# Causal attention on eight cores: score steps and their sums issued in pairs behind the maxima

## The chip, the cores and the metric

The kernel runs on all eight cores of one Trainium2 chip, two dies of four cores. Every core runs the same program on its own 256 of the 2048 rows. The metric is the device time in microseconds of the slowest core.

## The reference, cut to what matters

One macaron layer: half a feed-forward block, causal attention with 16 heads of 16 columns, half a feed-forward block.

```python
x = x + 0.5 * ffn(layernorm(x))
# attention, on layernorm(x), heads split, b = 1, s = 2048, HEAD_DIM = 16
scores = einsum('bhqd,bhkd->bhqk', Q, K) / sqrt(HEAD_DIM)
scores = where(causal, scores, -inf)
attn = softmax(scores, axis=-1)
out = einsum('bhqk,bhkd->bhqd', attn, V)
x = x + out @ Wo.T
x = x + 0.5 * ffn(layernorm(x))
```

## The kernel before

Each core makes the first feed-forward block, keys and values of all 2048 rows, and the queries, the attention and the last block of its own 256 rows (two tiles t of 128). Keys are kept as three bfloat16 parts each, stacked along the 128 partitions; further rows of the stack bring in the negative maximum of each query, so that a score step gives scores less their maxima.

The order of the whole program is one list, `ORDER`, made by `make_order`. Each engine walks through this list and issues its own part of every event; no engine changes the order. Within `make_order` the helper `score(n)` advances the attention by n steps. There are 96 steps (t, g, kt): t is the tile of queries, g one of four groups of four heads, kt a block of 128 keys. For t = 0 each group has 8 steps (steps 0 to 31), for t = 1 it has 16 (steps 32 to 95). The last 8 steps of each group are diagonal: a mask is added by a matmul of its own, and with growing kt fewer queries take part.

A step consists of three parts on two engines:

- `s` (score): TensorE multiplies keys and queries of four heads, four bfloat16 matmuls that use the whole array, into one bank of PSUM (L1251; for diagonal steps the mask's matmul ahead of them, L1247).
- the exponential of this bank on ScalarE (L834), from PSUM into one of four buffers `pr`. It waits for the scores, and for the sums of the step four before, which read the same buffer (L833).
- `pv` (sums): TensorE multiplies the probabilities by the values of the four heads, in float32, two passes of four matmuls with 17 columns of weights each, one per 32 columns of the array (L1266). All of them add into bank 1. The sums lag the scores by `LAG` = 3 steps and wait for the step's exponential.

When a group of heads is done, `acc` copies its sums out of bank 1 on ScalarE (L841), and the first sums of the next group (kt = 0) wait for this copy. Two steps later `accT` turns the copied sums on TensorE (L1273) and VectorE divides by the row sums. At step (1, 1, 3) the list holds `turn` of a block of the first tile's rows (TensorE L1070), its copy on ScalarE (L722), the rows' statistics on VectorE (L879, L886) and `spread`, a small ScalarE instruction that reads them (L744).

The maxima of tile 1 (`max1`, TensorE L1222 into banks 2 to 5, VectorE reads them) are fed between the score steps, in pieces, from the list `late`. Behind the last of them the list holds only score steps with lagging sums, to step 95 and three more sums. Then comes the attention's end and the feed-forward block of the own rows.

Banks of PSUM are given out by `psum_banks`: scores take banks 6 and 7 in turn. `bank_free` lets an event wait until the one that used its bank before is released; for scores this is the exponential of that bank.

Of the kernel before, what the change touches and what calls it, by code (L numbers as in the profile page):

```python
# [18 lines left out]
CORES = 8  # L19
# [20 lines left out]
NG = H // G  # L40
# [13 lines left out]
LAG = 3  # L54
# [22 lines left out]
def make_order():  # L77

    order = []
    add = order.append  # L80

    def maxima(t):

        steps, pieces = [], 0
        turns = []
        for s in range(2):
            for g in range(NG):
                for j in range(G):
                    steps.append(("max", t, G * g + j, s))
                    pieces += 1  # L90
                    while turns and turns[0][0] <= pieces:
                        steps.append(("mturn", t, turns.pop(0)[1]))
                if s:
                    steps.append(("top", t, g))
                    turns.append((pieces + TURN_AFTER, g))
        for at, g in turns:

            steps += [("pause", t)] * (at - pieces) + [("mturn", t, g)]
            pieces = at
        return steps  # L100

    early, late = maxima(0), maxima(1)

    def feed(rows, n, kind):

        while n > 0 and rows:
            step, t, *what = rows.pop(0)
            if step != "pause":
                add((kind, *what) if step == "max" else (step, t, *what))
            n -= step in ("max", "pause")  # L110
            while rows and rows[0][0] not in ("max", "pause"):
                add(rows.pop(0))
# [24 lines left out]
    def statistics(kind, c):  # L137
        for j in range(tiles_of(c) if kind == "a" else TC):
            add(("stats", kind, c, j))
        add(("mean", kind, c))  # L140
        if kind == "a":
            add(("spread", c))
# [47 lines left out]
    steps = [(t, g, kt) for t in range(OT) for g in range(NG) for kt in range(CORES * (t + 1))]  # L190
    done = 0

    def score(n):
        nonlocal done
        for _ in range(n):
            if done < len(steps):
                add(("s", done))
            if done >= LAG:
                add(("pv", done - LAG))
                t, g, kt = steps[done - LAG]  # L200
                if kt == CORES * (t + 1) - 1:
                    add(("acc", t, g))
                elif kt == 1 and NG * t + g:
                    add(("accT", t - (g == 0), (g - 1) % NG))
                elif (t, g, kt) == (1, 0, 3):
                    add(("attT", 0))
                elif (t, g, kt) == (1, 0, 5):
                    add(("proj", 0))
                elif (t, g, kt) == (1, 1, 3):
                    add(("turn", "a", NC, 0))  # L210
                    statistics("a", NC)
            done += 1
# [8 lines left out]
    add(("zero",))  # L221
    feed(early, len(early), "max0")
    score(2)
    add(("rows", "b", end))
    add(("turn", "b", end, 0))
    score(1)
    add(("turn", "b", end, 1))
    score(3)
    for w in range(KC):
        add(("k", end, w))  # L230
# [12 lines left out]
    for n in range(pieces):  # L243
        score((n + 1) * left // pieces - n * left // pieces)
        feed(late, 1, "max1")
    for _ in range(NG * CORES):
        score(1)
        feed(late, 1, "max1")
        score(1)
    feed(late, len(late), "max1")  # L250
    score(LAG)
    first, second = NC, NC + 1
    add(("preroot",))
    add(("hid", 0, 0))
# [19 lines left out]
    add(("down", NT + 1))  # L274
    add(("root2", NT + 1))
    add(("norm", NT + 1))
    return order, steps


ORDER, STEPS = make_order()  # L280


def numbered(*kinds):
# [9 lines left out]
def psum_banks():  # L293

    rings = {"up": (2, 3), "k": (2, 3), "max0": (2, 3), "down": (4, 5), "v": (4, 5), "moe": (6, 7), "max0m": (6, 7), "s": (6, 7)}
    used = {2: 0, 4: 0, 6: 0}
    own = {"hid": 2, "hturn": 4, "moe": 6, "down": 7}
    banks = {}
    for e in ORDER:
        if e[0] in ("hid", "hturn"):  # L300
            banks[e] = (own[e[0]] + e[2],)
        elif e[0] in ("moe", "down") and e[1] >= NT:
            banks[e] = (own[e[0]],)
        elif e[0] in rings:
            ring = rings[e[0]]
            banks[e] = (ring[used[ring[0]] % 2],)
            used[ring[0]] += 1
        elif e[0] == "max1":
            pair = 2 + 2 * (sum(b[0] == "max1" for b in banks) % 2)
            banks[e] = (pair, pair + 1)  # L310
        elif e[0] == "turn":
            banks[e] = (LATE_TURN_BANK,) if e[1:] == ("b", NC - 1, 1) else (e[3],)
        elif e[0] in ("q", "mturn", "accT", "attT", "proj"):
            banks[e] = (0,)
    return banks


BANKS = psum_banks()
BEFORE = {}
for n, e in enumerate(BANKS):  # L320
# [1010 lines left out]
```

## Time and profile before

| | |
|---|---|
| Time, median of 3 runs | 293.06 us (290.19 to 319.59) |
| Time of the profiled execution | 289.56 us |
| Its span, slowest core (core 3) | 287.8 us |
| Spans of the eight cores | 285.6 to 287.8 us |
| TensorE (PE) busy | 262.3 us, 91% of the span |
| VectorE (DVE) busy | 166.8 us, 58% |
| ScalarE (ACT) busy | 136.6 us, 47% |

The span runs from the first to the last instruction of a core; the time of the execution has 1.8 us around it. Times within the profile count from the span's start. PE is the matmuls of TensorE, PEld its weight loads. Matmuls are pipelined: a group's busy time ends when the last result is out, and the next group can start before that. So the distance from one start to the next says what a group costs.

### The profile page before, as it was taken

The numbers are of one execution on the slowest core, as the hardware profiler recorded it, in microseconds if no ns is written. First come the engines' busy times: TensorE is split into PE (matmuls) and PEld (weight loads), VectorE is DVE, ScalarE is ACT, GpSimd is POOL, SyncE is SP. The second block draws the span as 40 slices with busy tenths as digits, with TensorE's granted clock in tenths as the row PEclk, the third lists the DMA queues.
The fourth block names the chain that finished last, engine by engine and source line by source line (L and its number), as shares of the span: only waits on it lengthen the run. The fifth ranks groups of instructions, "written<-read, shape, count | busy, mean of one in ns | idle before, by whom it ended". The sixth has DMA issues, their size and how long they took to land.

```text
span 287.8 us, 5746 instructions; the slowest of 8 cores (285.6 to 287.8 us)
## 1 busy us (share of the span) xinstructions
PE 262.3 (91%) x2232; PEld 196.5 (68%) x2232; DVE 166.8 (58%) x435; ACT 136.6 (47%) x292; POOL 35.0 (12%) x79
## 2 busy tenths in 40 slices
PE   6599999999999999999899959989879988999993
PEld 6488898789977788866788846644435545556782
DVE  1436987544775659886577862499996830000223
ACT  2357235963237733166521265533335458777521
POOL 4000300034000060001243000200020010000100
PEclk9689999999999999999999979999999999999998
DMA  6998011599902048400079204590000000000001
GB/s 74 314 279 248 0 43 32 128 192 220 164 2 74 0 112 146 73 2 2 3 189 184 36 0 112 139 182 13 2 1 2 2 2 2 2 2 3 0 0 36
DMA packets 15818, 21.73 MB, mean 76 GB/s; under 512 B 3056, under 2 KB 14064, under 8 KB 15408
## 3 DMA queue, kind: packets, MB, share of 16 engines
q1 hardware_dynamic: 15792, 21.38, 33.0%
q8 instruction: 17, 0.28, 0.5%
q14 instruction: 9, 0.07, 0.1%
HBM read 15.48 MB, written 3.80 MB: 67 GB/s over the span
## 4 chain that ended last, share of the span: by engine, by line
PE 75%; DVE 17%; DMA 3%; ACT 2%; issue 2%; SPq 0%; DVEq 0%; ACTq 0%
PE ps L1078 28%; PE ps L1152 22%; PE ps L1266 8%; DVE mxp L1017 6%; PE ps L1251 5%; DVE ps L912 4%; DMA raw_u<-in_up_w 3%; PE ps L1247 2%; PE ps L1210 2%; PE ps L1111 2%; PE ps L1070 2%; DVE xn L899 1%; PE ps L1222 1%; DVE Q L1029 1%; PE ps L1287 1%
## 5 line engine op out<-in xcount | busy, mean ns | idle before, releaser
L834 ACT ACTIVATE pr<-ps 128x512 f32<-128x512 f32 (+3 forms) x96 | 46.7, 493 | 35.1 <-PE ps L1251 33.2
L1152 PE MATMUL ps<-wd,hT 128*128 128x256 f32 x256 | 58.1, 380 | 0.0
L1078 PE MATMUL ps<-xT,wall 128*128 128x512 f32 x192 | 53.2, 424 | 0.6 <-DVE mxp L912 0.6
L1152 PEld LDWEIGHTS ps<-wd,hT 128*128 128x128 f32 x256 | 48.0, 190 | 6.2
L1078 PEld LDWEIGHTS ps<-xT,wall 128*128 128x128 f32 x192 | 37.0, 194 | 8.6 <-DVE mxp L912 0.9
L912 DVE CUSTOM_DVE_ANT_0 ps<-ps,mask 128x512 f32<-128x512 f32 (+1 forms) x48 | 41.3, 879 | 2.1 <-PE ps L1222 2.0
L1266 PE MATMUL ps<-pr,V 128*17 128x128 f32 (+6 forms) x768 | 34.4, 253 | 1.2 <-ACT sums L841 1.1
L1251 PE MATMUL ps<-Q,K 128*128 128x128 bf16 (+6 forms) x384 | 33.5, 209 | 1.2 <-DVE Q L1029 1.2
L1251 PEld LDWEIGHTS ps<-Q,K 128*128 128x128 bf16 x384 | 22.3, 100 | 9.5 <-issue 2.1
L795 ACT ACTIVATE sd<-mv,eps_z 128x1 f32<-128x1 f32 x18 | 5.3, 294 | 45.3 <-DVE mv L974 45.3
L765 ACT ACTIVATE relu<-ps 128x512 f32<-128x512 f32 x32 | 19.1, 597 | 13.7 <-PE ps L1078 13.4
L1078 PE MATMUL ps<-wall,xT 128*128 128x264 f32 (+1 forms) x132 | 24.8, 325 | 0.2 <-issue 0.2
L1222 PE MATMUL ps<-K,Q 128*128 128x512 bf16 x64 | 19.1, 383 | 3.6 <-DVE mxp L1017 2.0
L1078 PEld LDWEIGHTS ps<-wall,xT 128*128 128x128 f32 x132 | 19.7, 189 | 2.7 <-issue 0.4
L971 DVE TENSOR_TENSOR y<-ps,moe 128x256 f32<-128x256 f32 x18 | 7.6, 424 | 22.0 <-PE ps L1152 21.5
L1017 DVE TENSOR_REDUCE mxp<-ps 128x1 f32<-128x1024 f32 x16 | 18.4, 1215 | 3.1 <-PE ps L1222 3.1
L1041 DVE RECIPROCAL inv<-ps 128x4 f32<-128x4 f32 x8 | 1.4, 180 | 32.2 <-PE ps L1273 32.2
L712 ACT ACTIVATE hT<-relu 128x512 f32<-128x512 f32 x32 | 19.6, 624 | 0.0
L1266 PEld LDWEIGHTS ps<-pr,V 128*17 128x17 f32 x768 | 12.8, 95 | 8.7 <-ACT pr L834 1.6
L1078 PE MATMUL ps<-xT,wp 128*128 128x512 f32 (+1 forms) x72 | 15.0, 359 | 1.9 <-DVE Q L1029 1.1
L1247 PE MATMUL ps<-ahead,ident 128*128 128x80 bf16 (+2 forms) x64 | 14.8, 231 | 0.8 <-ACT pr L834 0.8
L775 ACT ACTIVATE moe<-ps,route 128x256 f32<-128x256 f32 x18 | 8.5, 474 | 13.7 <-DVE route L965 13.7
(107 smaller groups left out, 318.7 us busy)
## 6 DMA issues: line engine op xcount, KB each, us to landing
k_parts_d<-parts SPq DMA_DIRECT2D x8, 384.0 KB, 3.7
K<-k_parts_d SPq DMA_DIRECT2D x4, 768.0 KB, 8.8
raw_x<-in_xT SPq DMA_DIRECT2D x8, 256.0 KB, 7.6
K<-ones SPq DMA_DIRECT2D x4, 512.0 KB, 6.5
K<-k_parts_d SPq DMA_DIRECT2D x4, 512.0 KB, 10.9
raw_u<-in_up_w SPq DMA_DIRECT2D x4, 256.0 KB, 8.0
wd<-in_down_w SPq DMA_DIRECT2D x1, 1024.0 KB, 10.5
x<-in_x SPq DMA_DIRECT2D x2, 512.0 KB, 7.0
```

Of the source, the lines that this page charges most:

```text
L712: nc.scalar.activation(hidden(c)[:, u % IC], relu[:, u % 2], ACT.Square).then_inc(hid_done, 1)
L765: nc.scalar.activation(relu[:, u % 2], ps[:, bank_of(event), :], ACT.Relu).then_inc(relu_done, 1)
L775: nc.scalar.mul(moe[:, v % 2], ps[:, bank_of(event), 0:D], route[:, v % 2:v % 2 + 1]).then_inc(moe_scaled, 1)
L834: nc.scalar.activation(pr[:, e % NPR, :, q0:P], ps[:, bank_of(event), :].rearrange("p (j q) -> p j q", j=G)[:, :, q0:P], ACT.Exp, scale=SC ...
L912: return nc.vector.tensor_tensor_reduce(scores, scores, mask[:, first:first + w], 1.0, LOWEST, ALU.add, ALU.max, dst)
L1017: last = nc.vector.tensor_reduce(mxp[:, 1, h, 0:1], scores, AX.X, ALU.max)
L1078: mm = nc.tensor.matmul(dst, lhs(a, k), rhs(b, k), start=(n == 0), stop=(n == 3 * len(chunks) - 1))
L1152: mm = nc.tensor.matmul(ps[:, bank_of(ring), 0:D], hid[:, i, P * j:P * j + P], wd[:, i, :], start=(i == 0), stop=(i == IC - 1))
L1222: mm = nc.tensor.matmul(ps[:, BANKS[event][c], :], Q[:, 1, h, :], K[2 * s + c][:, h, :], start=True, stop=True)
L1247: nc.tensor.matmul(band, ident16[:], late.broadcast_to([P, G, q1 - q0]), start=True, stop=False, skip_group_check=True)
L1251: mm = nc.tensor.matmul(ps[:, bank_of(event), j * P + q0:j * P + P], K[kt // TC][:, h, P * (kt % TC):P * (kt % TC) + P], Q[:, t, h, q0:P], ...
L1266: mm = nc.tensor.matmul(ps[32 * j:32 * j + DH + 1, 1, P * g + q0:P * g + P], V[:, kt, G * g + j, :], pr[:, e % NPR, j, q0:P], start=(kt == ...
```

## The change

Steps and banks alone are touched. `score` gets a second argument `run`: with `run` = 2 it issues two scores, then two lagging sums. The loop that feeds the maxima ends when the list `late` is empty; all later steps go in pairs, and `PAIRED` holds the number of the first of them. From this step on, scores take banks 4 to 7 in turn (`4 + e % 4`) instead of 6 and 7. The lag stays 3, the four buffers of probabilities stay, and what hangs on a sum (`acc`, `accT`, `turn`) stays behind the same sum.

```diff
-    def score(n):
+    def score(n, run=1):
+
         nonlocal done
-        for _ in range(n):
-            if done < len(steps):
-                add(("s", done))
+        for i in range(n):
+            if i % run == 0:
+                for e in range(done, min(done + run, len(steps))):
+                    add(("s", e))
             if done >= LAG:
                 add(("pv", done - LAG))
                 t, g, kt = steps[done - LAG]
@@
-    for _ in range(NG * CORES):
+    while late:
         score(1)
         feed(late, 1, "max1")
         score(1)
-    feed(late, len(late), "max1")
-    score(LAG)
+    paired = done
+    score(len(steps) - done + LAG, 2)
@@
-    return order, steps
+    return order, steps, paired
@@
-ORDER, STEPS = make_order()
+ORDER, STEPS, PAIRED = make_order()
@@ def psum_banks
         elif e[0] in ("moe", "down") and e[1] >= NT:
             banks[e] = (own[e[0]],)
+        elif e[0] == "s" and e[1] >= PAIRED:
+            banks[e] = (4 + e[1] % 4,)
         elif e[0] in rings:
```

## Rows read from the trace of the kernel before

**Rows 1.** The page, part 4: the chain's longest lines, share of the span.

```profile
PE ps L1078 28%; PE ps L1152 22%; PE ps L1266 8%; DVE mxp L1017 6%; PE ps L1251 5%; DVE ps L912 4%; DMA raw_u<-in_up_w 3%; PE ps L1247 2%; PE ps L1210 2%; PE ps L1111 2%; PE ps L1070 2%; DVE xn L899 1%; PE ps L1222 1%; DVE Q L1029 1%; PE ps L1287 1%
```

**Rows 2.** Stretches: us, busy us (instructions) of each engine, granted clock, DMA.

```profile
234.50:264.00 29.50, 27.90 (x563) 16.34 (x557) 1.94 (x8) 22.07 (x47) 0.72 (x1) 1.00 0.01 3
```

**Rows 3.** Timeline, steady steps: start us, us, engine, line, operation, count, [idle before].

```profile
257.15 0.40 PE L1251 MATMUL ps<-Q,K 128*128 128x128 bf16 x4
257.48 0.41 PE L1266 MATMUL ps<-pr,V 128*17 128x128 f32 x8
...
257.58 0.60 ACT L834 ACTIVATE pr<-ps 128x512 f32<-128x512 f32 x1
...
257.82 0.40 PE L1251 MATMUL ps<-Q,K 128*128 128x128 bf16 x4
```

**Rows 4.** Timeline: S(0) ahead of S(1), and S(88) ahead of V(85).

```profile
166.29 0.39 PE L1247 MATMUL ps<-ahead,ident 128*128 128x512 bf16 x1
...
166.74 0.20 PE L1247 MATMUL ps<-ahead,ident 128*128 128x76 bf16 x1
...
258.50 0.39 PE L1247 MATMUL ps<-ahead,ident 128*128 128x512 bf16 x1
...
259.04 0.41 PE L1266 MATMUL ps<-pr,V 128*17 128x128 f32 x8
```

**Rows 5.** Timeline: V(76) ahead of S(80); then V(92) to V(95), last copy.

```profile
252.63 0.32 PE L1266 MATMUL ps<-pr,V 128*17 128x74 f32 x8
...
252.89 0.40 PE L1251 MATMUL ps<-Q,K 128*128 128x128 bf16 x4
...
263.35 0.26 PE L1266 MATMUL ps<-pr,V 128*17 128x74 f32 x4
...
263.49 0.35 PE L1266 MATMUL ps<-pr,V 128*17 128x56 f32 x16
...
263.59 0.37 PE L1266 MATMUL ps<-pr,V 128*17 128x38 f32 x12
...
263.75 0.24 PE L1266 MATMUL ps<-pr,V 128*17 128x20 f32 x8
...
264.06 0.27 ACT L841 COPY sums<-ps 128x128 f32<-128x128 f32 x1 [0.36 <-PE ps L1266]
```

**Rows 6.** Timeline, ScalarE: two exponentials that had both been waiting, X(55) and X(56).

```profile
237.31 0.58 ACT L834 ACTIVATE pr<-ps 128x512 f32<-128x512 f32 x1
...
237.79 0.59 ACT L834 ACTIVATE pr<-ps 128x512 f32<-128x512 f32 x1
```

**Rows 7.** Timeline, a group's end: V(78), S(82), X(82), the copy, V(80).

```profile
253.77 0.27 PE L1266 MATMUL ps<-pr,V 128*17 128x38 f32 x8
...
253.97 0.40 PE L1251 MATMUL ps<-Q,K 128*128 128x128 bf16 x4
...
254.41 0.60 ACT L834 ACTIVATE pr<-ps 128x512 f32<-128x512 f32 x1
...
254.90 0.26 ACT L841 COPY sums<-ps 128x128 f32<-128x128 f32 x1
...
255.31 0.41 PE L1266 MATMUL ps<-pr,V 128*17 128x128 f32 x8 [0.38 <-ACT sums L841]
```

**Rows 8.** Timeline: V(51), copy of the turned rows, S(56), V(53), S(57).

```profile
234.88 0.41 PE L1266 MATMUL ps<-pr,V 128*17 128x128 f32 x8
...
235.69 0.37 ACT L722 CAST xT<-ps 128x256 fp32r<-128x256 f32 x1
...
236.16 0.39 PE L1247 MATMUL ps<-ahead,ident 128*128 128x512 bf16 x1
...
236.70 0.41 PE L1266 MATMUL ps<-pr,V 128*17 128x128 f32 x8
...
237.95 0.21 PE L1247 MATMUL ps<-ahead,ident 128*128 128x76 bf16 x1 [0.83 <-ACT pr L834]
```

## The prediction

> **What bounds the kernel now.** I read the chain of work that ended last first: the score line L1251 and the line of the sums L1266 hold a quarter to a third of it [rows 1]. Then the table of stretches: in the 29.5 us from 234.5 to 264, all of which the change reaches, PE is busy for 27.9 us, ScalarE for 22.1, at a full granted clock (2.4 GHz) [rows 2]. So PE sets the pace there, and the question is what fills its time. Below, S(e) is the score step e, X(e) its exponential on ScalarE, V(e) its sums.
>
> The timeline of the steady part answers it. Full steps alternate: S starts at 257.15, V at 257.48, the next S at 257.82 [rows 3]. S to V takes 0.33 us, V to S 0.34, a step 0.67, two steps 1.34. But S is four matmuls of 128 columns, and at 2.4 GHz 512 columns are 0.21 us. About 0.1 us lies at each change of kind.
>
> Is it the change that costs this, or would every group of matmuls show it? Two places tell. At the start of the stage S(0) and S(1) follow each other with no V between: from the start of one (a band of 512 columns and 512 of scores) to the next 0.45 us. The same shape ahead of a V takes 0.54 [rows 4]. S behind S saves 0.09 us. At the end four V follow each other: 74 columns wide, V(92) needs 0.14 us until V(93) starts. A V of the same width ahead of an S needs 0.26 [rows 5]. V behind V saves 0.12 us. A pair saves 0.21 us, and a full pair takes 1.13 us instead of 1.34.
>
> A rule of the Trainium skill speaks against this. Rows 5 show V(93) starting 0.14 us after V(92), whose first four matmuls last 0.26 us. The page "TensorE: Matmul & The Clock Gate" (Part 3, the mechanism) says that a weight load overlaps matmuls in flight only if it goes to another group of rows. V uses all 128 rows each time, so by the rule V behind V would gain nothing, nor S behind S, and the sum would be that of the second rival; by the rows it is the one worked out here. The rows are of this kernel, and I go by them.
>
> **The change part by part.** Steps 0 to 53 keep their order: the loop that feeds maxima has 11 pieces left (8 maxima, 3 pauses), two steps each, from 32 on. Steps 54 to 95 make 21 pairs: S(e), S(e+1), V(e-3), V(e-2), with e even. No instruction is added or removed. Scores go to banks 4 to 7, so S(e) waits for X(e-4) instead of X(e-2). X(e+1) still waits for V(e-3), as there are four buffers of probabilities; that V now stands behind both scores.
>
> *Does that hold ScalarE up?* In a full pair S(e) starts at 0, S(e+1) at 0.22, V(e-3) at 0.55, V(e-2) at 0.78, the next S at 1.13. X starts 0.43 after its S (257.15 to 257.58, rows 3): X(e) at 0.43. A full V is seen done 0.48 after its start: 0.41 of matmuls [rows 3] and 0.07 on the way, as from V(95) (0.24 long, at 263.75) to the copy at 264.06 [rows 5]. X(e+1) thus starts at about 1.05, X(e+2) at 1.56. Each lasts 0.60, but a waiting one started 0.48 behind the one before [rows 6], so the 0.51 between them is enough, and V(e+1), which needs X(e+1), comes at 2.81. ScalarE isn't the bound. The bounds for two exponentials are 0.96 us (fully overlapped) and 1.20 (not at all); I take the former, since it is the row of two that were already waiting.
>
> *Plain pairs.* Thirteen pairs have nothing else in them (56 to 62, 70 to 78, 86 to 92): 13 x 0.21 = 2.73 us saved. Diagonal steps are shorter on ScalarE and PE alike; the change of kind in them is the same (rows 5 come from them).
>
> *Pairs with a transpose.* Between V(51) and V(52) PE turns a row block, between V(65) and V(66) and V(81) and V(82) it turns sums (accT). Those use the whole array as S does. Before, each stood between a V and an S; now between two V's, which adds as many changes as the pair removes. Three pairs at nothing; the bound is 0 to 0.21 each, and I take 0 by the count.
>
> *The wait for the statistics.* Before, ScalarE's queue is X(54), the copy of the turned rows, the small `spread`, X(55). It stands still while VectorE makes the statistics: copy at 235.69 [rows 8], X(55) at 237.31 [rows 6], 1.62 us. PE, with two banks, stops: V(53) starts at 236.70, S(57) could at 237.04, but starts at 237.95 [rows 8], 0.91 late. Now X(55) goes ahead of that copy. By the trace's clock: S(54) at 234.55 (V(51) stood 0.33 behind it at 234.88, rows 8), S(55) 234.77, V(51) 235.10. S(54), S(55), V(51), the turn and V(52) have as many changes of kind in either order, so S(56) starts at 236.16 as before [rows 8]. X(55) waits for V(51) until 235.60, the copy starts at 236.08, X(56) 1.62 later at 237.70, done at 238.3. PE goes on into banks 4 to 7: S(57) 236.61, V(53) 236.97, V(54) 237.20, S(58) 237.54, S(59) 237.79, V(55) 238.10, V(56) 238.33, when X(56) is just done. Saved 0.85 us, between 0.6 and 0.91 by how the two meet.
>
> *The ends of two groups.* V(64) and V(80) write where ScalarE first has to copy out the sums of the group before; I follow V(80), and V(64) is alike. Before, the copy stands behind X(82) only, and S(83) fills part of PE's wait: copy at 254.90, V(80) at 255.31 [rows 7], 2.42 us after S(80) at 252.89 [rows 5]. After the change V(80) comes right behind V(79) and the copy stands behind X(83) as well. From S(80) = 0: S(81) 0.22, V(77) 0.55, V(78) 0.65 (V(77) is 56 columns wide, 0.10 as from V(93) to V(94), rows 5), S(82) 0.85 (0.20 as from 253.77 to 253.97, rows 7), S(83) 1.07, V(79) 1.40. X(80) 0.43; X(81) 0.91; X(82) 1.39; X(83) 1.87; the copy 0.49 later (254.41 to 254.90, rows 7) at 2.36; V(80) 0.41 behind it at 2.77. That is 0.35 us longer than before, net of what pairs 80 and 82 save: PE waits 1.25 us where it waited 0.46. Twice: 0.70 lost. Without overlap of exponentials it would be 0.70 each; with a wait as short as now, -0.42 each.
>
> *The end.* In the last pair V(95) has to wait for X(95) anyway; counted at nothing. The feed-forward behind it starts earlier by the sum, and nothing there waits for anything else of this stage.
>
> **Sum.** -2.73 - 0.85 + 0.70 = -2.9 us. The profiled execution took 289.56 (287.8 of it the span): 286.7 by its own time. The runs shown have a median of 293.06 and a lowest of 290.19, so 0.6 to 3.5 above it; I add 0.8 and predict 287.5.
>
> **The rivals.** *Exponentials don't overlap and ScalarE becomes the pace.* 1.20 against 1.13 in the four pairs of full steps that no wait interrupts (70, 72, 86, 88): +0.3; both group ends +0.35 more: +0.7; the statistics +0.1. Gain 1.8, time 287.8 by the profiled execution. For it: 0.60 is the duration in every row. Against it: the 0.48 of rows 6, and 0.49 in rows 7. The Trainium skill's "TensorEngine Tiling" (Performance Considerations, PSUM bottleneck) warns that a faster TensorE makes the reading of PSUM the limit; the trace agrees only in that ScalarE is the next busiest, 22.1 of 29.5 us.
>
> *Pairs save nothing, and the time ends above before.* If the 0.1 us belonged to the first weight load of every step, which carries the step's waits, only the new wait at the group ends would remain. V(79) then starts 1.74 after S(80), X(83) 2.06, the copy 2.55, V(80) 2.96: +0.54 twice, less 0.85: 289.8, 0.2 above before. It decides once a pair saves under 0.015 us. Against it: V(93) and S(1) carry their own waits and follow without a gap [rows 4, 5].
>
> *The group ends cost no more than now.* Then -2.73 - 0.85 - 0.84 = -4.4: 285.1. Against it: ScalarE takes its work in the order of the list.
>
> **How the numbers follow.** The forecast 0.70 (285.8 to 289.5 for it alone, with the spread between runs), exponentials not overlapping 0.10, nothing saved 0.08, cheap group ends 0.07, none of these 0.05. The range 285.0 to 291.0 reaches from the cheap group ends to nothing saved with one more microsecond between runs. A measurement of this kernel tells about 2% (5.8 us) from no change; no case reaches that, so faster takes 0.07 and slower 0.06, both from cases I don't see and from sizes wrong by twice, and 0.87 stays for within 2%.
>
> **What would show it.** From 234.5 us on, S of a full pair 0.22 apart, then V 0.33 later and the second V 0.23 behind it; pairs of full steps 1.13 us apart. No wait of PE for X around 237. PE waits of 1.2 to 1.3 us for the copy ahead of V(64) and V(80). The copy of the last sums at about 261.2 instead of 264.06 [rows 5]. The prediction is wrong if V behind V starts 0.34 later as before, if pairs run at 1.2 us with PE waiting for exponentials, or if the granted clock falls below 1.00 in the stretch.

## The result, and the profile after

The changed kernel takes 288.56 us (median of 18 runs, 287.11 to 293.6), the kernel before 293.14 (18 runs). The ratio is 0.9878 with a 95% interval of 0.9854 to 0.9903, so some 3.6 us less. The ratio leaves out runs in a slower state (three of the kernel before took 313 us and more), while the medians, 4.6 us apart, are of all runs. The two profiled executions differ by only 1.0 us (289.56 and 288.55), and that is no contradiction: the work ahead of S(54) differs from core to core, so that S(54) starts at 232.5 to 234.6 us on the cores of the one and at 232.5 to 235.7 on those of the other, and the slowest core decides. The stretch that the change reaches is far steadier. From the first matmul of S(54) to the first of the feed-forward behind V(95) it takes 29.36 to 29.37 us on all eight cores before, and 26.60 to 26.62 on all eight after: 2.77 us less. From there to the end of the span every core takes 23.7 to 23.9 us in both. So the stretch gives 2.77 of the 3.6 us; the interval begins at 2.8, and what the rest is, if it is more than chance, is not shown. What follows compares that stretch, in which a difference of a tenth of a microsecond shows; in the time of an execution it doesn't.

The page's chain after the change, to be held against [rows 1]: the score line now is L1255, that of the sums L1270, and the shares have hardly moved, since the whole difference is 1% of the span.

```profile
PE ps L1082 28%; PE ps L1156 22%; PE ps L1270 7%; DVE mxp L1021 6%; PE ps L1255 6%; DVE ps L916 4%; DMA raw_u<-in_up_w 3%; PE ps L1214 2%; PE ps L1226 2%; PE ps L1251 2%; PE ps L1115 2%; DVE xn L903 1%; PE ps L1074 1%; DVE Q L1033 1%; PE ps L1291 1%
```

The stretch from S(54) to the feed-forward in the table of stretches (slowest core, 5), beside [rows 2]. TensorE's granted clock is full; ScalarE has the same 47 instructions in a shorter time.

```profile
235.70:262.30 26.60, 24.03 (x560) 16.61 (x556) 1.88 (x8) 20.84 (x47) 0.73 (x1) 1.00 0.01 3
```

The timeline of a full pair, beside [rows 3]: S(70) and S(71) are one run of eight matmuls, V(67) and V(68) one of sixteen, then the next pair begins.

```profile
246.48 0.62 PE L1255 MATMUL ps<-Q,K 128*128 128x128 bf16 x8
...
247.03 0.63 PE L1270 MATMUL ps<-pr,V 128*17 128x128 f32 x16
...
247.59 0.39 PE L1251 MATMUL ps<-ahead,ident 128*128 128x512 bf16 x1
```

S to V is 0.55 us for two scores (0.33 for one before), V to S 0.56 for two sums (0.34), together 1.11. Two single steps took 1.34. So a second score costs 0.22 us and a second V as much. By the rule about groups of rows that the prediction weighed (the Trainium skill, "TensorE: Matmul & The Clock Gate", Part 3), V behind V would have gained nothing; here it gains 0.12 us on the same 128 rows, and the measurement decides. The same part of that page of the Trainium skill also lets a weight load run ahead into a background weight buffer, which the prediction left out. Another page of the Trainium skill, "TensorEngine Tiling" (Key Properties), says that a change of tiling mode drains TensorE. The trace agrees that this change costs: S uses the whole array and V four column tiles, and each change takes 0.09 to 0.12 us.

S and V also differ in type, bfloat16 against float32. That the type isn't what costs, accT shows, which is float32 on the whole array: in the kernel before S follows 0.17 us after its start (the first two lines), in the changed one V follows after 0.25 (the last two).

```profile
245.60 0.33 PE L1273 MATMUL ps<-ident,sums 128*128 128x128 f32 x1
245.77 0.39 PE L1251 MATMUL ps<-Q,K 128*128 128x128 bf16 x4
...
245.88 0.33 PE L1277 MATMUL ps<-ident,sums 128*128 128x128 f32 x1
246.13 0.41 PE L1270 MATMUL ps<-pr,V 128*17 128x128 f32 x8
```

The end of a group, beside [rows 7] (here the first of the two): V(63) stands alone at 243.18, the copy on ScalarE comes a full microsecond later, V(64) waits 1.22 us for it where V(80) waited 0.38 behind one more S.

```profile
241.79 0.62 PE L1255 MATMUL ps<-Q,K 128*128 128x128 bf16 x8
241.85 2.48 ACT L838 ACTIVATE pr<-ps 128x80 f32<-128x80 f32 x5 [0.17 <-PE ps L1270]
...
242.34 0.36 PE L1270 MATMUL ps<-pr,V 128*17 128x56 f32 x16
...
242.63 0.62 PE L1255 MATMUL ps<-Q,K 128*128 128x128 bf16 x8
...
243.18 0.24 PE L1270 MATMUL ps<-pr,V 128*17 128x20 f32 x8
244.21 0.28 ACT L845 COPY sums<-ps 128x128 f32<-128x128 f32 x1
...
244.64 0.41 PE L1270 MATMUL ps<-pr,V 128*17 128x128 f32 x8 [1.22 <-ACT sums L845]
```

The statistics, beside [rows 8]: ScalarE still stands still between the copy of the turned rows at 237.48 and X(56) at 239.09 (1.61 us, 1.62 before), but PE meanwhile does S(56) to S(59).

```profile
237.48 0.37 ACT L726 CAST xT<-ps 128x256 fp32r<-128x256 f32 x1
237.50 0.39 PE L1251 MATMUL ps<-ahead,ident 128*128 128x512 bf16 x1
...
237.95 0.20 PE L1251 MATMUL ps<-ahead,ident 128*128 128x76 bf16 x1
...
238.30 0.63 PE L1270 MATMUL ps<-pr,V 128*17 128x128 f32 x16
...
238.86 0.21 PE L1251 MATMUL ps<-ahead,ident 128*128 128x76 bf16 x1
238.88 0.29 ACT L748 ACTIVATE eps_z<-mv_a,eps_t 128x1 f32<-128x1 f32 x1 [1.04 <-DVE mv_a L890]
...
239.09 0.58 ACT L838 ACTIVATE pr<-ps 128x512 f32<-128x512 f32 x1
239.10 0.20 PE L1251 MATMUL ps<-ahead,ident 128*128 128x76 bf16 x1
```

The stretch by its parts (us), each from the start of one group of matmuls to the start of another. The forecast column takes the prediction's terms apart in the same way; the first part also holds a pair with the turn, at nothing.

| from, to | before | after | difference | forecast |
|---|---|---|---|---|
| S(54), S(60): turn, statistics, 2 pairs | 5.43 | 4.36 | -1.07 | -1.27 |
| S(60), S(64): 2 pairs | 2.19 | 1.73 | -0.46 | -0.42 |
| S(64), V(64): end of a group | 2.42 | 2.85 | +0.43 | +0.35 |
| V(64), S(70): accT | 1.84 | 1.84 | 0 | 0 |
| S(70), S(80): 5 pairs | 6.46 | 5.30 | -1.16 | -1.05 |
| S(80), V(80): end of a group | 2.42 | 2.85 | +0.43 | +0.35 |
| V(80), S(86): accT | 1.84 | 1.84 | 0 | 0 |
| S(86), S(94): 4 pairs | 5.45 | 4.53 | -0.92 | -0.84 |
| S(94), feed-forward | 1.31 | 1.30 | -0.01 | 0 |
| sum | 29.37 | 26.60 | -2.77 | -2.88 |

### The profile page after: what moved, and what is told of

It is laid out like the page before. It is cut to its first block, busy times and chain, and to the rows that moved or that the text cites. A ratio compares the mean times of both kernels' runs of the same rounds, so it can differ in the third digit from the quotient of the medians.

```text
span 286.0 us, 5746 instructions; the slowest of 8 cores (282.8 to 286.0 us)
## 1 busy us (share of the span) xinstructions
PE 259.5 (91%) x2232; PEld 196.3 (69%) x2232; DVE 165.8 (58%) x435; ACT 135.4 (47%) x292; POOL 35.0 (12%) x79
## 4 chain that ended last, share of the span: by engine, by line
PE 74%; DVE 17%; DMA 3%; ACT 3%; issue 2%; SPq 0%; DVEq 0%; ACTq 0%
PE ps L1082 28%; PE ps L1156 22%; PE ps L1270 7%; DVE mxp L1021 6%; PE ps L1255 6%; DVE ps L916 4%; DMA raw_u<-in_up_w 3%; PE ps L1214 2%; PE ps L1226 2%; PE ps L1251 2%; PE ps L1115 2%; DVE xn L903 1%; PE ps L1074 1%; DVE Q L1033 1%; PE ps L1291 1%
## 5 line engine op out<-in xcount | busy, mean ns | idle before, releaser
L838 ACT ACTIVATE pr<-ps 128x512 f32<-128x512 f32 (+3 forms) x96 | 45.5, 494 | 36.1 <-PE ps L1255 33.6
L1082 PE MATMUL ps<-xT,wall 128*128 128x512 f32 x192 | 52.3, 419 | 0.6 <-DVE mxp L916 0.6
L1270 PE MATMUL ps<-pr,V 128*17 128x128 f32 (+6 forms) x768 | 32.5, 259 | 2.9 <-ACT sums L845 2.8
L1255 PE MATMUL ps<-Q,K 128*128 128x128 bf16 (+6 forms) x384 | 31.5, 212 | 1.2 <-DVE Q L1033 1.1
L1255 PEld LDWEIGHTS ps<-Q,K 128*128 128x128 bf16 x384 | 22.3, 101 | 9.6 <-issue 2.7
L1226 PE MATMUL ps<-K,Q 128*128 128x512 bf16 x64 | 20.0, 398 | 3.6 <-DVE mxp L1021 2.1
L1270 PEld LDWEIGHTS ps<-pr,V 128*17 128x17 f32 x768 | 13.8, 97 | 9.9 <-ACT pr L838 3.7
L1082 PEld LDWEIGHTS ps<-xT,wp 128*128 128x128 f32 x72 | 11.6, 194 | 5.1 <-issue 2.1
L688 POOL TENSOR_TENSOR parts<-rest,parts 128x512 bf16<-128x512 f32 x8 | 9.1, 1160 | 48.3 <-ACT parts L811 48.3
```

The source lines that it names most:

```text
L688: nc.gpsimd.tensor_tensor(parts[:, n % 2, 2], rest[:, n % 2], parts[:, n % 2, 1], ALU.subtract).then_inc(part_l, 1)
L838: nc.scalar.activation(pr[:, e % NPR, :, q0:P], ps[:, bank_of(event), :].rearrange("p (j q) -> p j q", j=G)[:, :, q0:P], ACT.Exp, scale=SC ...
L1082: mm = nc.tensor.matmul(dst, lhs(a, k), rhs(b, k), start=(n == 0), stop=(n == 3 * len(chunks) - 1))
L1226: mm = nc.tensor.matmul(ps[:, BANKS[event][c], :], Q[:, 1, h, :], K[2 * s + c][:, h, :], start=True, stop=True)
L1255: mm = nc.tensor.matmul(ps[:, bank_of(event), j * P + q0:j * P + P], K[kt // TC][:, h, P * (kt % TC):P * (kt % TC) + P], Q[:, t, h, q0:P], ...
L1270: mm = nc.tensor.matmul(ps[32 * j:32 * j + DH + 1, 1, P * g + q0:P * g + P], V[:, kt, G * g + j, :], pr[:, e % NPR, j, q0:P], start=(kt == ...
```

## The experiments

Ten runs. Where a time was taken, its ratio to the kernel before stands with its interval; "the stretch" is that from S(54) to the feed-forward, and unless said otherwise it is alike on all eight cores to 0.02 us.

**Order or banks? Pairs on two banks.** The four banks are taken back, the pairs stay.

```diff
-        elif e[0] == "s" and e[1] >= PAIRED:
-            banks[e] = (4 + e[1] % 4,)
```

> Pairs as in the changed kernel, but scores in banks 6 and 7 in turn as before. The measure is the stretch from the first matmul of S(54) to the first of the feed-forward behind V(95): 29.37 us before, 26.60 after. Theory (a pair saves 0.21 us only if four banks let S(e+1) go without X(e-1)): S(e+1) now waits for X(e-1), which itself waited for V(e-5), so a pair of full steps takes 0.60 + 0.06 + 0.33 + 0.48 = 1.47 us instead of 1.12, longer than the 1.34 before; the stretch 29 to 30.5. Rival (the order alone does it, the banks are of no account): 26.6.

The stretch is 31.72 to 31.74 us on four cores: 2.4 us longer than before. On the others it is 33.06 to 34.30, as their clock fell (last section). S(e+1) waits for the bank, as expected; here S(75) for X(73), of the timeline of core 0:

```profile
249.14 0.21 PE L1249 MATMUL ps<-ahead,ident 128*128 128x76 bf16 x1
...
249.77 0.21 PE L1249 MATMUL ps<-ahead,ident 128*128 128x76 bf16 x1 [0.23 <-ACT pr L836]
...
250.07 0.63 PE L1268 MATMUL ps<-pr,V 128*17 128x128 f32 x16
```

The scores of that pair are 0.63 us apart instead of 0.24. The expected 29 to 30.5 was missed, and so was the theory's 1.47 us for a pair of full steps: S(70) to S(72) takes 1.13. Against the kernel before, the five pairs from S(70) to S(80) lose next to nothing (6.54 us against 6.46), the two ends of groups most of it (3.36 us each against 2.42): V(79) comes 1.00 us behind S(82) instead of 0.55, since S(83) waits for X(81). Pairs without banks of their own are worse than no pairs.

**Four banks without pairs.** `score` runs with one step at a time to the end; the banks stay four.

```diff
-    score(len(steps) - done + LAG, 2)
+    score(len(steps) - done + LAG)
```

> Four banks as in the changed kernel, but steps one by one (S, V, S, V) as before. Theory: steps of 0.67 us stay, as each change of kind still costs; only PE's wait of 0.91 us at S(57), while the statistics are made, goes, since S(57) and S(58) have banks of their own; the group ends cost 0.46 us each as before; the stretch 29.37 - 0.9 = 28.5. Rival (the gain came from free banks, not from the order): steps of 0.56 us and the stretch at 26.6 or below.

The stretch is 28.44 us. Nearly all of the 0.93 us that it saves against the kernel before lies in the part from S(54) to S(60), 4.53 us against 5.43; the plain steps are as before, 6.46 us from S(70) to S(80). S(57), a wait of 0.91 us before [rows 8], now follows V(53) at once:

```profile
238.05 0.41 PE L1270 MATMUL ps<-pr,V 128*17 128x128 f32 x8
238.40 0.21 PE L1251 MATMUL ps<-ahead,ident 128*128 128x76 bf16 x1
```

This kernel and the changed one have the same banks, the same instructions and only another order. Their five pairs from S(70) to S(80) differ by 1.16 us, 0.23 for each pair. That is the price of two changes of kind, shown by the order alone.

**Does the statistics' wait belong to ScalarE's queue?** In the kernel before, with no pairs and two banks, `spread` alone moves six steps back.

```diff
-        if kind == "a":
+        if kind == "a" and c != NC:
             add(("spread", c))
@@
                     statistics("a", NC)
+                elif (t, g, kt) == (1, 1, 9):
+                    add(("spread", NC))
```

> The kernel before with one thing changed: the small instruction spread, which reads the first tile's statistics, stands six steps later in the list, behind V(57) instead of V(51). No pairs, two banks. Theory (PE's wait of 0.91 us at S(57) is ScalarE's queue standing still for VectorE's statistics): X(55) goes right behind the copy of the turned rows, at about 236.1 instead of 237.3, the wait is gone, the stretch from S(54) to the feed-forward is 29.37 - 0.9 = 28.45, as much as four banks alone gave (28.44). Rival (the wait belongs to the turn and its copy): 29.2 or more.

The stretch is 28.46 us on all eight cores, 0.91 less than before. X(55) starts 0.27 us after the copy of the turned rows has started, where before it was 1.62, and S(57) follows V(53):

```profile
239.26 0.37 ACT L724 CAST xT<-ps 128x256 fp32r<-128x256 f32 x1
...
239.53 0.60 ACT L836 ACTIVATE pr<-ps 128x512 f32<-128x512 f32 x1
...
240.27 0.41 PE L1268 MATMUL ps<-pr,V 128*17 128x128 f32 x8
...
240.61 0.21 PE L1249 MATMUL ps<-ahead,ident 128*128 128x76 bf16 x1
```

So about a third of what the change gives was to be had by moving one small instruction in the list.

**The first pair's bank.** S(55) of the changed kernel starts 0.41 us behind S(54), not 0.22. Here the four banks begin with 4 and 5, which nobody reads any more.

```diff
-            banks[e] = (4 + e[1] % 4,)
+            banks[e] = (4 + (e[1] + 2) % 4,)
```

> The changed kernel with the four banks begun two further on: S(54) and S(55) take banks 4 and 5, which the maxima left long before, S(56) and S(57) banks 6 and 7. Theory (in the changed kernel S(55) starts 0.41 us behind S(54) instead of 0.22, because it takes the bank that X(53) still reads): S(55) starts 0.22 behind S(54), V(51), the turn and the statistics come 0.19 us earlier, and the stretch is 26.60 - 0.19 = 26.41. Rival (the 0.19 us is hidden again by the wait for the statistics, or comes from elsewhere): 26.55 to 26.6.

The stretch is 26.41 us, and S(54) and S(55) are one run of eight matmuls of 0.62 us:

```profile
237.03 0.62 PE L1255 MATMUL ps<-Q,K 128*128 128x128 bf16 x8
```

In the changed kernel, S(54) and S(55) come out as eight matmuls of 0.81 us, with a weight load that waits for an exponential in the middle:

```profile
235.70 0.81 PE L1255 MATMUL ps<-Q,K 128*128 128x128 bf16 x8
236.11 0.23 PEld L1255 LDWEIGHTS ps<-Q,K 128*128 128x128 bf16 x4 [0.19 <-ACT pr L838]
236.44 0.41 PE L1270 MATMUL ps<-pr,V 128*17 128x128 f32 x8
```

**The group's end: the copy's queue.** The two copies go to VectorE, which has next to nothing to do there; the rest of the changed kernel stays.

```diff
-                elif kind == "acc":
+                elif kind == "acc" and tuple(what) not in ((1, 1), (1, 2)):
@@ on VectorE
+                elif kind == "acc" and tuple(what) in ((1, 1), (1, 2)):
+                    t, g = what
+                    v_.wait_ge(pv_done, GROUP_END[(t, g)])
+                    v_.wait_ge(acc_turned, NG * (t - 1) + g + 1)
+                    nc.vector.tensor_copy(sums[:, g], ps[:, 1, g * P:(g + 1) * P]).then_inc(acc_out, 1)
```

> The changed kernel with the copies of the sums of groups (1, 1) and (1, 2) on VectorE instead of ScalarE. Theory (the copy waits behind two exponentials in ScalarE's queue): VectorE copies as soon as V(63) is done, PE's wait ahead of V(64) falls from 1.3 to 0.55 us, twice: the stretch 26.6 - 1.5 = 25.1, ratio to before about 0.983. Rival (the wait is for V(63) itself and for the way there and back): no more than 0.2 us less.

The stretch is 25.18 us, the ratio 0.9862 (0.9813 to 0.9910). S(64) to V(64) takes 2.14 us instead of 2.85. VectorE copies 0.31 us behind the start of V(63), though ScalarE is still at its exponentials:

```profile
243.78 2.48 ACT L838 ACTIVATE pr<-ps 128x80 f32<-128x80 f32 x5 [0.17 <-PE ps L1275]
...
245.11 0.24 PE L1275 MATMUL ps<-pr,V 128*17 128x20 f32 x8
245.42 0.29 DVE L1043 COPY sums<-ps 128x128 f32<-128x128 f32 x1 [4.64 <-PE ps L1275]
245.86 0.41 PE L1275 MATMUL ps<-pr,V 128*17 128x128 f32 x8 [0.51 <-ACT pr L838]
```

**The group's end: where the pairs are cut.** One more single step ahead of the pairs, so that a group's last sums end a pair.

```diff
+    score(1)
     paired = done
     score(len(steps) - done + LAG, 2)
```

> One more single step ahead of the pairs, so that a pair is odd and even: S(65) S(66) V(62) V(63), then S(67) S(68) V(64) V(65). A group's last sums are then the last of their pair, and two scores stand between them and the next group's first sums. Theory: the copy comes behind X(65), X(66) only, at 1.40 us after S(65), and V(64) is ready at 1.40 and starts at 1.81: a wait of 0.4 instead of 1.3 at both ends (-1.7 us); accT stands behind a pair, not within one (2 x -0.21); the turn stands alone; PE waits 0.3 for X(55) at V(55). The stretch 24.1 to 24.6, some 2.2 us less than the changed kernel; ratio to before about 0.980. Rival (the cost of the group ends has another cause than the order of V and copy, and stays): 26.2 to 26.6.

The stretch is 24.43 us, the ratio 0.9862 (0.9786 to 0.9937). Two scores now stand between V(63) and V(64), the copy is behind one exponential less, and the wait is 0.56 us:

```profile
242.29 0.31 PE L1271 MATMUL ps<-pr,V 128*17 128x38 f32 x16
242.53 0.62 PE L1256 MATMUL ps<-Q,K 128*128 128x128 bf16 x8
243.28 0.28 ACT L846 COPY sums<-ps 128x128 f32<-128x128 f32 x1
...
243.71 0.63 PE L1271 MATMUL ps<-pr,V 128*17 128x128 f32 x16 [0.56 <-ACT sums L846]
```

That is 0.15 more than expected at each end, and the stretch is inside the expected 24.1 to 24.6. In time neither this kernel nor the one with VectorE's copies can be told from the changed kernel (0.9878); their gain over it is shown in the stretch alone.

**Both together.** Odd pairs and VectorE's copies.

> Odd pairs as in e3_odd and the two copies on VectorE as in e4_dve_copy. Theory: PE's remaining wait of 0.59 us at each group end in e3_odd (V(63) to V(64) 1.34 us, of which 0.75 are work) goes, since VectorE's copy is done 0.72 us behind V(63); the stretch 24.43 - 1.2 = 23.25; 6.1 us under the kernel before, ratio to it about 0.978. Rival (both do the same thing, only once to be had): 24.2 or more.

The stretch is 23.30 us; V(63) to V(64) is 0.78 us, with no wait in it. The ratio is 0.9792 (0.9742 to 0.9842).

**And `spread` moved back.**

> e6_odd_dve with spread behind V(57) as well. Theory: with four banks and odd pairs PE no longer waits for X(55), so nothing is left to gain: within 0.1 us of e6_odd_dve in the stretch. Rival (four banks only shift the wait to V(55)): 0.3 less.

The stretch is 22.99 us, 0.31 less: the rival's number, and my theory was wrong. In e6_odd_dve V(54) and V(55) still stretch to 0.94 us, as V(55) waits for X(55), behind `spread`:

```profile
238.71 0.29 ACT L749 ACTIVATE eps_z<-mv_a,eps_t 128x1 f32<-128x1 f32 x1 [1.04 <-DVE mv_a L891]
...
238.91 1.98 ACT L839 ACTIVATE pr<-ps 128x512 f32<-128x512 f32 x4
239.01 0.94 PE L1276 MATMUL ps<-pr,V 128*17 128x128 f32 x16
```

The same kernel was then timed:

> The same kernel as e7_odd_dve_spread (odd pairs, the two copies on VectorE, spread behind V(57)), timed. Its stretch is 22.99 us, 6.4 under the kernel before and 3.6 under the changed one. Theory (nothing outside the stretch changes): ratio to before about 0.978, some 285.5 us. Rival (later parts give some of it back): 0.985 or more.

The ratio to the kernel before is 0.9803 (0.9759 to 0.9848), 286.24 us in the median; e6_odd_dve had 286.27. The last 0.3 us can't be told in the time. Both are some 2% faster than the kernel before, and both intervals end below that of the changed kernel (0.9854 to 0.9903). In the stretch of this version the table of stretches shows no idle time of PE:

```profile
237.00:259.99 22.99, 22.99 (x560) 16.97 (x556) 2.47 (x10) 20.05 (x45) 0.73 (x1) 1.00 0.01 4
```

**Four and four.** With VectorE's copies, four scores and then four sums.

```diff
-    score(len(steps) - done + LAG, 2)
+    score(len(steps) - done + LAG, 4)
```

> e4_dve_copy with four scores, then four lagging sums, in place of two and two; the lag of 3, four banks and four buffers of probabilities stay. Theory (changes of kind are half as many, but X(e+1) now waits for V(e-3) behind four scores, and ScalarE falls behind): from X(e+1) at 1.48 us on the exponentials follow at 0.48, S(e+7) waits for X(e+3); a full four takes 2.44 us against 2.24 for two pairs; the stretch 25.3 to 27, no better than the 25.18 of e4_dve_copy. Rival (only TensorE's changes of kind count): a full four takes 2.0 us and the stretch falls to 23.5 or below.

The stretch is 26.74 us, 1.56 more than the 25.18 of the pairs. More than half of that, 0.86 us, lies between S(54) and S(62), where the trace shows the wait for the statistics again: in the order of fours `spread` (243.10) stands behind X(57), X(58) starts behind it at 243.30, and V(58) waits 0.93 us.

```profile
243.10 0.29 ACT L748 ACTIVATE eps_z<-mv_a,eps_t 128x1 f32<-128x1 f32 x1 [1.04 <-DVE mv_a L890]
...
243.30 1.62 ACT L838 ACTIVATE pr<-ps 128x440 f32<-128x440 f32 x5
243.87 0.38 PE L1275 MATMUL ps<-pr,V 128*17 128x110 f32 x8 [0.93 <-ACT pr L838]
```

From S(62) to S(70) and from S(78) to S(86), each with a group's end, the fours lose 0.21 and 0.26 us. Away from these places they are nearly as good as pairs: the four from S(70) to S(74) takes 2.25 us, where the same steps in pairs take 2.48 and 2.44 was expected; the next, from S(74) to S(78), takes 2.39 against 2.04. That loss is the one that the theory meant. In the timeline of this second four S(74) and S(75) stand 0.24 us apart, but S(76) and S(77) come 0.44 and 0.49 later, each behind an exponential.

```profile
250.95 2.01 ACT L838 ACTIVATE pr<-ps 128x512 f32<-128x512 f32 x4 [0.76 <-PE ps L1275]
251.41 0.21 PE L1256 MATMUL ps<-ahead,ident 128*128 128x76 bf16 x1
...
251.65 0.20 PE L1256 MATMUL ps<-ahead,ident 128*128 128x76 bf16 x1
...
252.09 0.21 PE L1256 MATMUL ps<-ahead,ident 128*128 128x80 bf16 x1
...
252.58 0.21 PE L1256 MATMUL ps<-ahead,ident 128*128 128x80 bf16 x1
```

Before that ScalarE had stood idle for 0.76 us, waiting for sums, as X(e+1) needs the buffer that V(e-3) reads. Fours with more buffers, or with `spread` moved back, were not tried.

## Why the prediction came out as it did

**The bound.** PE sets the pace of the stretch, and a part of its time is changes of kind: shown by the kernel with four banks and no pairs, which differs from the changed one in the order alone.

**Plain pairs.** Forecast 0.21 us each, measured 0.23 (1.16 for five). The term of 2.73 us for thirteen pairs is thus nearer to 3.0. The two rows behind it, 0.09 and 0.12, were differences of times given to a hundredth.

**ScalarE isn't the bound.** No exponential delays a pair of full steps in the changed kernel, which follow each other at 1.11 us, where the rival without overlap has 1.20. In the kernel with four and four, the four exponentials from 250.95 on take 2.01 us together, though each lasts 0.56 to 0.60. The Trainium skill ("ScalarE: Activation LUTs", What ACT_TABLE_LOAD costs) has 93 ns of overlap for ACTIVATEs back to back, and the trace agrees: 0.58 long and 0.48 apart [rows 6]. But ScalarE's order and buffers become the limit soon, as the fours show.

**Pairs with a transpose.** Forecast nothing, measured nothing for the two with accT (1.84 us before and after).

**The statistics.** The mechanism was right, ScalarE's queue behind `spread`; moved alone, it gave 0.91. The sum's term was too large: the part S(54) to S(60) gave 1.07 us instead of 1.27, and with its two plain pairs at the measured 0.23 each, 0.61 are left for the statistics instead of 0.85. The step that failed is "S(54) 234.55, S(55) 234.77". It took all four banks to be free, though S(55)'s bank 7 was still the old turn's, read by X(53). That costs 0.19 us, and with free banks first it is gone (26.41).

**The ends of two groups.** Forecast 0.35 us each, measured 0.43. The step is the chain X(80) to the copy, forecast 2.36 us behind S(80) and measured 2.42 at the first end, and 0.43 instead of 0.41 from there to V. That the copy's place in ScalarE's queue is the cause is shown twice, by moving it to VectorE and by cutting the pairs elsewhere.

**Sum and time.** The misses go both ways and leave -2.77 us against -2.88. That the total came so near is in part luck, as the pairs gave some 0.3 us more than forecast and the other two terms 0.4 less. The time is luck in part as well. The predicted 287.5 is 1.1 under the median of 288.56. The 0.8 us in it for the spread between runs was a guess: 18 runs of the kernel before have their median 3.6 above its profiled execution, and with that the sum would have given 290.2, further off on the other side. The profiled execution of the changed kernel is at its median. The other rivals were that the pairs save nothing, and that the ends of groups cost no more than before; the table of parts excludes both.

## What to carry to other kernels

Where TensorE alternates between full-array matmuls and column-tiled ones, count the changes: here each pair of them cost 0.23 us, and putting like behind like gives it back only if there are banks and buffers enough that the second of a kind needs nothing new. Before cutting a sequence into pairs, look at what stands at the cut: the same pairs moved by one step, and a copy moved to an idle engine, gave more than the change itself (26.60 to 23.30 us, after 29.37 to 26.60). Judge such changes by a stretch of the trace on all cores, not by the execution's time.

## What the runs showed that I had not expected

With pairs on two banks, the granted clock of TensorE fell within the stretch on four of the eight cores, on one of them twice. On core 5 it did so behind the second group's end, where PE had been busy for 2.66 of 4 us and had waited 0.28 and then 1.02 us; the clock column of the table of stretches:

```profile
257.00:261.00 4.00, 2.66 (x59) 1.72 (x52) 0.00 (x0) 2.67 (x6) 0.00 (x0) 0.97 0.00 0
261.00:265.00 4.00, 4.00 (x51) 2.24 (x49) 0.41 (x2) 2.08 (x4) 0.00 (x0) 0.61 0.02 4
265.00:270.67 5.67, 5.02 (x129) 3.45 (x127) 0.00 (x0) 3.65 (x9) 0.00 (x0) 1.00 0.02 4
```

0.61 is mostly the lower level of 1.2 GHz. The part from V(80) to S(86) took 2.83 us there against 1.84 on core 0, the next to S(94) 5.87 against 5.49, and the whole stretch 33.10 against 31.74: one such fall costs 1.3 to 1.4 us on the three cores that had one. The changed kernel, with waits of 1.22 us at the same places, kept the full clock on all eight cores. But so did four cores of the kernel with two banks, with the same steps and waits as the other four. What decides it is not shown.
